# Graph layer with routed experts on one core: gate logits of the nodes stage computed with the gate weights stationary

## Chip, cores and metric

The kernel runs on one core of a Trainium2 chip. The metric is the device time of one execution in microseconds (us); below, TensorE is PE, VectorE DVE, ScalarE ACT and GpSimd POOL, as in the profile.

## What is computed

For 6250 nodes of 256 features and 100000 edges the reference computes, in f32, a neighbour mean with two linear maps, a linear attention over 8 heads, and then a feed-forward layer in which each node goes to one of 8 experts. What matters for the change is how the expert is chosen:

```python
xn = _layernorm(x, axis=-1)
x = x + _L0_gnn_ref(xn, ...) + _L0_mix_ref(xn[None], ...)[0]
h = _layernorm(x, axis=-1)
logits = h @ gate_w + gate_b            # (6250, 256) @ (256, 8)
probs = softmax(logits); idx = argmax(probs); prb = probs[idx]
pos = position of the node among those of its expert, in node order
kept = pos < C                          # C = 977
buf[idx, pos] = h                       # rows of each expert
hmid = relu(einsum('ecd,edf->ecf', buf, w1) + b1); ybuf = einsum('ecf,efd->ecd', hmid, w2) + b2
x = x + ybuf[idx, pos] * prb * kept
```

## The kernel before

The program has three stages in a row, each a block with a barrier behind it: `edges` (to about 1558 us of the trace), `nodes` (to about 1685 us) and `experts` (to the end). The change touches `nodes` alone.

`nodes` works on 49 blocks of 128 nodes (NB), in 7 batches of 7 blocks (NT, NQ). `XA` holds for each block a row part x1 and a part for its layer norm. Every engine runs the same loop over steps `n` and does in step `n` what belongs to block `n` minus a lag; semaphores tie the engines together, and on each engine the order is the written one.

- DVE completes x1 of block n (L1346), takes its statistics (L1352), and for a whole batch the variance (L1359), then after ACT's square root the scale and offset (L1340, L1342). Three pieces per step of the routing of an earlier batch follow (`route`, pieces 0 to 19, L1290 to L1334): bias, maximum, one-hot of the chosen expert, prefix counts, row index `sidx`.
- ACT, in step n: for the first block of a batch the square root (L1213); then the copy of the transposed block from PSUM to `ut` (L1220, lag GATE); then the normalization of the block after it (L1225, lag NORM = GATE - 1), and once per batch the exponential for the softmax (L1230). Square root and exponential each need their own table, and ACT_TABLE_LOAD rows show each load.
- PE, in step n: two transposes of the normalized block into `psU` (L1243), once per batch the two routing products with `ones` and `less` (L1248, L1249), and the gate product of the block before (L1257, lag GATE + 1). The transposed block is the stationary operand there (two halves of 128 x 128) and the gate weights `gw` move (8 columns), so logits arrive with nodes on partitions, 8 columns per block, in `psL`. An f32 matmul is two records in the trace, a transpose one.
- POOL scatters the 7 blocks of a batch to the experts' rows in DRAM (L1369) once `sidx` of the batch is ready. SP loads expert 0's weights and stores x1.

`ut` holds two blocks; ACT waits for the gate product of two blocks earlier before it writes a half. The routing of a batch starts one step after its last gate product; its lag is `ROUTE = GATE + NQ + 1`.

Of the kernel before, what the change touches and what calls it, by code (L numbers as in the profile page):

```python
# [6 lines left out]
ACT = mybir.ActivationFunctionType  # L7
AX = mybir.AxisListType
F32 = mybir.dt.float32
# [7 lines left out]
P = 128  # L17
N, D = 6250, 256
# [8 lines left out]
NX, F = 8, 1024  # L27
# [46 lines left out]
NQ = 7  # L74
# [55 lines left out]
def xcols(b):  # L130

    return ds(b * RW + XO, D)
# [45 lines left out]
def build_program(nc, x, src, dst, w1t, w2t, gb1, gb2, kw, kb, vw, vb, gate_w, gate_b, f1, fb1, f2, fb2, out):  # L178
# [4 lines left out]
    with ExitStack() as ctx:  # L183
# [24 lines left out]
        with ExitStack() as c2:  # L208

            k["XA"] = c2.enter_context(nc.sbuf_tensor("XA", [P, NB * RW], F32))  # L210
            with ExitStack() as c:
                edges(nc, c, k, dram, x, src, dst, w1t, w2t, gb1, gb2, kw, kb, vw, vb, gate_w, gate_b)
            with ExitStack() as c:
                nodes(nc, c, k, dram, f1, f2, fb2, out)
# [927 lines left out]
def nodes(nc, ctx, kk, dram, f1, f2, fb2, out):  # L1142
# [5 lines left out]
    def sb(name, shape, dt):  # L1148
        return ctx.enter_context(nc.sbuf_tensor(name, shape, dt))

    def sem(name):
        return ctx.enter_context(nc.semaphore(name))

    XA, ident, ones, eps, gw, gb = (kk[n] for n in ("XA", "ident", "ones", "eps", "gw", "gb"))
    bank = kk["psum"]
    psU, psL = bank[4:6], bank[6:8]
# [5 lines left out]
    nsd = sb("nsd", [P, NQ], F32)  # L1162
    nrs = sb("nrs", [P, NQ], F32)
    nmr = sb("nmr", [P, NQ], F32)
    ut = sb("ut", [P, 2 * D], F32)
    less = sb("less", [P, P], F32)
    seg = sb("seg", [P, LW], F32)
    carry = sb("carry", [P, NX], F32)
# [4 lines left out]
    s_x1, s_v, s_nv, s_ns, s_nr, s_x2, s_u, s_ut, s_lg = (sem(n) for n in (  # L1173
        "x1_ready", "node_steps", "x1_variance", "x1_std", "x1_scale", "x1_normal", "x1n_transposed", "x1n_t_copied",
        "logits"))
    s_mx, s_ex, s_oh, s_pf, s_rt, s_sl = (sem(n) for n in (
        "logit_max", "logit_exp", "expert_onehot", "expert_prefix", "prefix_read", "slots_ready"))
    s_sc, s_xo = sem("rows_scattered"), sem("x1_stored")
    block = ctx.enter_context(nc.Block())
    NT = NB // NQ  # L1180
    NORM, GATE = NQ + 1, NQ + 2
    ROUTE = GATE + NQ + 1
    STEPS = (NT - 1) * NQ + ROUTE + NQ

    def blk(n, lag):

        return n - lag if 0 <= n - lag < NB else None

    def batch(n, lag):

        return (n - lag) // NQ if (n - lag) % NQ == 0 and 0 <= n - lag < NB else None

    @block.sync
    def _(sp):
        def store(t, nb):
            sp.dma_start(out[t * NQ * P:(t * NQ + nb) * P, :].rearrange("(j p) d -> p j d", p=P),
                         xblocks(XA, t * NQ, nb)).then_inc(s_xo, 16)
        load_weights(sp, kk["w1_0"], kk["w2_0"], kk["b2_0"], f1, f2, fb2, 0, kk["s_w0"])
        for t in range(NT - 1):
            sp.wait_ge(s_x1, (t + 1) * NQ)  # L1200
            store(t, NQ)
        sp.wait_ge(s_x1, NB)
        store(NT - 1, NQ - 1)
        sp.dma_start(out[(NB - 1) * P:N, :], XA[0:LASTROWS, xcols(NB - 1)]).then_inc(s_xo, 16)
        sp.wait_ge(s_xo, 16 * (NT + 1))

    @block.scalar
    def _(act):
        for n in range(STEPS):
            t = batch(n, NORM)  # L1210
            if t is not None:
                act.wait_ge(s_nv, t + 1)
                act.activation(nsd[:, :], nmv[:, 1:2 * NQ:2], ACT.Sqrt, bias=eps[:, :]).then_inc(s_ns, 1)  # L1213
            m = blk(n, GATE)
            if m is not None:
                g = m % 2
                act.wait_ge(s_u, m + 1)
                if m >= 2:
                    act.wait_ge(s_lg, m - 1)
                act.activation(ut[:, g * D:(g + 1) * D], psU[g][:, 0:D], ACT.Copy).then_inc(s_ut, 1)  # L1220
            m = blk(n, NORM)
            if m is not None:
                if m % NQ == 0:
                    act.wait_ge(s_nr, m // NQ + 1)
                act.activation(XA[:, m * RW:m * RW + D], XA[:, xcols(m)], ACT.Identity, bias=nmr[:, m % NQ:m % NQ + 1],  # L1225
                               scale=nrs[:, m % NQ:m % NQ + 1]).then_inc(s_x2, 1)
            t = batch(n, ROUTE + 1)
            if t is not None:
                act.wait_ge(s_mx, t + 1)
                act.activation(r3[:, :], r3[:, :], ACT.Exp).then_inc(s_ex, 1)  # L1230

    @block.tensor
    def _(pe):
        for n in range(STEPS):
            m = blk(n, GATE)
            if m is not None:
                g = m % 2
                pe.wait_ge(s_x2, m + 1)
                if m >= 2:
                    pe.wait_ge(s_ut, m - 1)  # L1240
                o = m * RW
                for k in range(2):
                    ins = pe.transpose(psU[g][:, k * P:(k + 1) * P], XA[:, o + k * P:o + (k + 1) * P], ident[:, :])  # L1243
                ins.then_inc(s_u, 1)
            t = batch(n, ROUTE + 3)
            if t is not None:
                pe.wait_ge(s_oh, t + 1)
                pe.matmul(psL[t % 2][:, PT:PT + LW], ones[:, :], r1[:, :], start=True, stop=True)  # L1248
                pe.matmul(psL[t % 2][:, PD:PD + LW], less[:, :], r1[:, :], start=True, stop=True).then_inc(s_pf, 1)  # L1249
            m = blk(n, GATE + 1)  # L1250
            if m is not None:
                g, t, j = m % 2, m // NQ, m % NQ
                pe.wait_ge(s_ut, m + 1)
                if j == 0 and t >= 2:
                    pe.wait_ge(s_rt, t - 1)
                for k in range(2):
                    ins = pe.matmul(psL[t % 2][:, j * NX:(j + 1) * NX], ut[:, g * D + k * P:g * D + (k + 1) * P],  # L1257
                                    gw[:, k * NX:(k + 1) * NX], start=(k == 0), stop=(k == 1))
                ins.then_inc(s_lg, 1)

    @block.vector
    def _(v):
# [73 lines left out]
        for n in range(STEPS):  # L1336
# [12 lines left out]
            if m is not None:  # L1349
                v.wait_ge(s_x1, m + 1)  # L1350
                o = m % NQ * 6
                step(v.bn_stats(nst[:, o:o + 6], XA[:, xcols(m)]))  # L1352
            if n >= ROUTE and (n - ROUTE) // NQ < NT:
                for s in range(3):
                    route((n - ROUTE) // NQ, 3 * ((n - ROUTE) % NQ) + s)
            if batch(n + 1, NORM) is not None:
# [225 lines left out]
```

## Time and profile before

| | us |
|---|---|
| median of 3 runs (2149.88 to 2158.72) | 2154.21 |
| profiled execution, its own time | 2154.07 |
| its span in the trace | 2152.4 |
| nodes stage, first transposes (1567.12) to last (1657.78) | 90.66 |
| busy over the span: PE / PE weight loads | 1588.4 / 884.7 |
| busy over the span: DVE / ACT / POOL | 1393.3 / 723.0 / 1031.4 |

Starts are counted in us from the start of the span, so that a row's start tells where in the program it lies. The profiled execution lies 0.14 us under the median of the runs. PE busy counts matmul records, PEld weight loads beside them; PEclk is the clock granted to PE as a share of 2.4 GHz, so 0.50 is 1.2 GHz.

### The profile page before, as it was taken

How to read it: one execution, taken by the hardware profiler on the slowest of the kernel's cores; microseconds unless marked ns; L12 is line 12 of the kernel's file. 1: busy time of each engine (PE TensorE's matmuls, PEld its weight loads, DVE VectorE, ACT ScalarE, POOL GpSimd, SP SyncE). 2: the span in 40 equal slices, each digit the busy share in tenths (PEclk: the TensorE clock that was granted, in tenths of full speed). 3: DMA queues.
4: the chain of work that ended last, by engine and by line, in shares of the span. 5: the costliest groups of instructions: out<-in, count | busy, mean ns of one | idle time of the engine just before them, and what ended most of it. 6: DMA issues, size and time to landing. Idle time of an engine off the chain costs nothing. (4 is left out here: it accounts for less than half of the span.)

```text
span 2152.4 us, 27422 instructions
## 1 busy us (share of the span) xinstructions
PE 1588.4 (74%) x6551; PEld 884.7 (41%) x6551; DVE 1393.3 (65%) x4056; ACT 723.0 (34%) x2020; POOL 1031.4 (48%) x1021
## 2 busy tenths in 40 slices
PE   4666887766667777666655558788766599999997
PEld 3552332332223222222222224444366366666665
DVE  7568998888888878776665656555476144444444
ACT  3336996004667666400000001111055122222221
POOL 2001001777777776677777777777425111111111
PEclk9788999778999999855555557766555799999999
DMA  5117000333333333733333334444745422222200
GB/s 166 40 39 302 22 0 19 100 102 99 99 101 96 99 91 86 92 98 103 105 104 100 104 111 127 125 125 122 81 159 184 138 88 89 98 90 90 89 26 5
DMA packets 89176, 210.64 MB, mean 98 GB/s; under 512 B 20627, under 2 KB 49849, under 8 KB 86081
## 3 DMA queue, kind: packets, MB, share of 16 engines
q0 software_dynamic: 51888, 138.08, 24.1%
q1 hardware_dynamic: 35496, 70.56, 9.7%
q10 hardware_dynamic: 1680, 0.67, 0.2%
q8 instruction: 52, 0.85, 0.2%
q14 instruction: 60, 0.48, 0.1%
HBM read 163.98 MB, written 49.89 MB: 99 GB/s over the span
## 5 line engine op out<-in xcount | busy, mean ns | idle before, releaser
L872 DVE TENSOR_TENSOR XA<-XA,bank 128x257 f32 x880 | 369.3, 420 | 352.1 <-PE bank L627 323.4
L419 POOL DMA_INDIRECT G<-xn_parts,idx x440 | 445.4, 1012 | 296.3 <-DVE srcl L964 143.9
L500 ACT ACTIVATE LV<-LH,v 125x128 f16<-125x128 f16 x1490 | 449.8, 387 | 276.2 <-DVE LH L1035 264.9
L606 PE MATMUL bank<-HT,LV 125*128 125x488 f16 (+1 forms) x1600 | 393.3, 357 | 160.0 <-ACT LV L500 87.1
L419 POOL DMA_INDIRECT w<-xn_parts,idx x440 | 444.5, 1010 | 134.0 <-issue 134.0
L606 PEld LDWEIGHTS bank<-HT,LV 125*128 125x128 f16 x1600 | 121.3, 98 | 365.7 <-ACT LV L500 203.8
L1552 POOL DMA_INDIRECT out<-ob,tok x64 | 66.4, 1038 | 401.6 <-DVE ob L1538 398.9
L626 PE MATMUL bank<-G,S 128*128 128x257 f16 x440 | 151.3, 344 | 132.8 <-DMA G<-xn_parts,idx 105.9
L1476 PE MATMUL bank<-w,ht 128*117 128x256 f32 (+1 forms) x1024 | 223.7, 379 | 0.0
L1465 PE MATMUL bank<-xt,w 128*128 128x468 f32 (+1 forms) x512 | 215.0, 578 | 0.8 <-ACT xt L1490 0.8
L626 PE MATMUL bank<-w,S 128*128 128x257 f16 x440 | 150.5, 342 | 85.3 <-DMA w<-xn_parts,idx 64.4
L1476 PEld LDWEIGHTS bank<-w,ht 128*117 128x117 f32 (+1 forms) x1024 | 188.8, 186 | 30.5 <-issue 0.4
L1500 ACT ACTIVATE ht<-bank,b1c 128x468 f32<-128x468 f32 (+1 forms) x128 | 85.6, 669 | 333.6 <-PE bank L1465 333.6
L1529 DVE TENSOR_TENSOR y<-bank,b 128x256 f32<-128x256 f32 (+1 forms) x64 | 27.2, 425 | 234.4 <-PE bank L1476 234.4
L627 PE MATMUL bank<-G,S 128*128 128x256 f16 x440 | 155.4, 353 | 0.0
L627 PE MATMUL bank<-w,S 128*128 128x256 f16 x440 | 154.0, 350 | 0.0
L1040 DVE TENSOR_SCALAR HT<-iota_t,tf 125x488 f16<-125x488 f16 x448 | 150.9, 362 | 0.0
L626 PEld LDWEIGHTS bank<-G,S 128*128 128x128 f16 x440 | 46.9, 107 | 235.9 <-DMA G<-xn_parts,idx 176.6
L1465 PEld LDWEIGHTS bank<-xt,w 128*128 128x128 f32 x512 | 98.0, 192 | 109.1 <-issue 106.7
L851 DVE TENSOR_TENSOR S<-iota,srcl 128x1024 f16<-128x1024 f16 x110 | 134.0, 1218 | 2.2 <-issue 2.2
L626 PEld LDWEIGHTS bank<-w,S 128*128 128x128 f16 x440 | 46.6, 106 | 197.9 <-DMA w<-xn_parts,idx 134.6
L510 ACT ACTIVATE work<-work 128x768 f32<-128x768 f32 (+1 forms) x17 | 13.9, 818 | 317.9 <-DVE work L1071 317.9
(217 smaller groups left out, 2083.9 us busy)
## 6 DMA issues: line engine op xcount, KB each, us to landing
w<-f SPq DMA_DIRECT2D x16, 1024.0 KB, 7.5
expert_rows<-G SPq DMA_DIRECT2D x7, 2048.0 KB, 21.3
xb<-expert_rows SPq DMA_DIRECT2D x8, 1028.0 KB, 11.3
xb<-expert_rows SPq DMA_DIRECT2D x8, 939.7 KB
G<-xn_parts,idx POOLq DMA_INDIRECT x440, 2.8
w<-xn_parts,idx POOLq DMA_INDIRECT x440, 2.8
XA<-x SPq DMA_DIRECT2D x6, 1024.0 KB, 5.7
xn_parts<-G POOLq DMA_DIRECT2D x12, 512.0 KB, 3.7
```

What stands on the lines that cost most here:

```text
L419: pool.indirect_dma_start(g[:, o:o + 2 * D], None, tab, bass.IndirectOffsetOnAxis(ap=idx[:, t:t + 1], axis=0)).then_inc(s_g[t % RING], 16)
L500: ins = act.activation(LV[0:EP, (2 * q + n) * P:(2 * q + n + 1) * P], LH[0:EP, q * P:(q + 1) * P], ACT.Copy, scale=v[0:EP, ds(col, 1)])
L606: ins = pe.matmul(psV[n][:, 0:tiles], LV[0:EP, (2 * q + n) * P:(2 * q + n + 1) * P], HT[0:EP, q * TMAX:q * TMAX + tiles], start=False, sto ...
L626: pe.matmul(psA[t % AR][:, 0:AGW], lhs, g[:, o + D:o + 2 * D + 1], start=True, stop=True)
L627: pe.matmul(psA[t % AR][:, 0:D], lhs, g[:, o:o + D], start=False, stop=True, skip_group_check=True).then_inc(s_tile, 1)
L851: v.tensor_tensor(S[:, t % SR * P:(t % SR + SB) * P].rearrange("p (j n) -> p j n", n=P), iota_1[:, :].unsqueeze(1).to_broadcast([P, SB, P] ...
L872: v.tensor_tensor(XA[:, ds(o, AGW)], XA[:, ds(o, AGW)], psA[t % AR][:, 0:AGW], ALU.add).then_inc(s_ev, 1)
L1040: v.tensor_scalar(HT[0:EP, (q + j) * TMAX:(q + j) * TMAX + tiles], iota_t[0:EP, 0:tiles], tf[0:EP, k + j:k + j + 1], None, ALU.is_equal).t ...
L1465: ins = pe.matmul(psH[f % 2][:, 0:cols], w1[q][:, k * F + f * P:k * F + (f + 1) * P], xt[n % 2][:, k * TQ * P:k * TQ * P + cols], start=(k ...
L1476: ins = pe.matmul(psY[m % 2][0:rp, 0:D], ht[:, f * TQ * P + m * rp:f * TQ * P + (m + 1) * rp], w2[q][:, f * D:(f + 1) * D], start=(f == 0) ...
L1500: act.activation(ht[:, f * TQ * P:f * TQ * P + cols], psH[f % 2][:, 0:cols], ACT.Relu, bias=b1c[:, e * FT + f:e * FT + f + 1]).then_inc(s_ ...
L1552: pool.indirect_dma_start(out, bass.IndirectOffsetOnAxis(ap=tok[0:rp, s:s + 1], axis=0), ob[0:rp, s * D:(s + 1) * D], None, bounds_check=N ...
```

## The change

In the gate product the operands change places: `gw` (128 x 8 per half) is the stationary operand, and the transposed rows move, four blocks (512 columns) or three (384) at a time. The logits then lie with experts on partitions, 8 x 512 or 8 x 384, in two banks `psE`. ACT copies them to `le` in SBUF (a new step), and PE transposes them block by block, 128 x 8 each, into the columns of `psL` where they were before. `ut` grows from two blocks to two batches. The routing's lag grows by two steps. DVE's, POOL's and SP's instructions are the same.

```diff
--- before.py
+++ after.py
@@ -1162,7 +1162,11 @@
     nsd = sb("nsd", [P, NQ], F32)
     nrs = sb("nrs", [P, NQ], F32)
     nmr = sb("nmr", [P, NQ], F32)
-    ut = sb("ut", [P, 2 * D], F32)
+    NW = NQ * P
+    ut = sb("ut", [P, 2 * 2 * NW], F32)
+    le = sb("le", [NX, NW], F32)
+    psE = bank[2:4]
+    PARTS_OF = ((0, 4), (4, NQ))
     less = sb("less", [P, P], F32)
     seg = sb("seg", [P, LW], F32)
     carry = sb("carry", [P, NX], F32)
@@ -1173,18 +1177,27 @@
     s_x1, s_v, s_nv, s_ns, s_nr, s_x2, s_u, s_ut, s_lg = (sem(n) for n in (
         "x1_ready", "node_steps", "x1_variance", "x1_std", "x1_scale", "x1_normal", "x1n_transposed", "x1n_t_copied",
         "logits"))
+    s_lt, s_lc = sem("logits_t"), sem("logits_t_copied")
     s_mx, s_ex, s_oh, s_pf, s_rt, s_sl = (sem(n) for n in (
         "logit_max", "logit_exp", "expert_onehot", "expert_prefix", "prefix_read", "slots_ready"))
     s_sc, s_xo = sem("rows_scattered"), sem("x1_stored")
     block = ctx.enter_context(nc.Block())
     NT = NB // NQ
     NORM, GATE = NQ + 1, NQ + 2
-    ROUTE = GATE + NQ + 1
+    ROUTE = GATE + NQ + 3
     STEPS = (NT - 1) * NQ + ROUTE + NQ
 
     def blk(n, lag):
 
         return n - lag if 0 <= n - lag < NB else None
+
+    def part(n, lag):
+
+        m = blk(n, lag)
+        if m is not None:
+            for h, (j0, j1) in enumerate(PARTS_OF):
+                if m % NQ == j1 - 1:
+                    return m // NQ, h, j0, j1
 
     def batch(n, lag):
 
@@ -1215,9 +1228,17 @@
             if m is not None:
                 g = m % 2
                 act.wait_ge(s_u, m + 1)
-                if m >= 2:
-                    act.wait_ge(s_lg, m - 1)
-                act.activation(ut[:, g * D:(g + 1) * D], psU[g][:, 0:D], ACT.Copy).then_inc(s_ut, 1)
+                t, j = m // NQ, m % NQ
+                if t >= 2 and j == 0:
+                    act.wait_ge(s_lt, 2 * t - 2)
+                act.activation(ut[:, t % 2 * 2 * NW:(t % 2 + 1) * 2 * NW].rearrange("p (k w) -> p k w", k=2)[:, :, j * P:(j + 1) * P],
+                               psU[g][:, 0:D].rearrange("p (k w) -> p k w", k=2), ACT.Copy).then_inc(s_ut, 1)
+            if part(n, GATE + 2) is not None:
+                t, h, j0, j1 = part(n, GATE + 2)
+                act.wait_ge(s_lt, 2 * t + h + 1)
+                if t:
+                    act.wait_ge(s_lg, (t - 1) * NQ + j1)
+                act.activation(le[:, j0 * P:j1 * P], psE[h][0:NX, 0:(j1 - j0) * P], ACT.Copy).then_inc(s_lc, 1)
             m = blk(n, NORM)
             if m is not None:
                 if m % NQ == 0:
@@ -1247,16 +1268,24 @@
                 pe.wait_ge(s_oh, t + 1)
                 pe.matmul(psL[t % 2][:, PT:PT + LW], ones[:, :], r1[:, :], start=True, stop=True)
                 pe.matmul(psL[t % 2][:, PD:PD + LW], less[:, :], r1[:, :], start=True, stop=True).then_inc(s_pf, 1)
-            m = blk(n, GATE + 1)
-            if m is not None:
-                g, t, j = m % 2, m // NQ, m % NQ
-                pe.wait_ge(s_ut, m + 1)
-                if j == 0 and t >= 2:
+            if part(n, GATE + 3) is not None:
+                t, h, j0, j1 = part(n, GATE + 3)
+                pe.wait_ge(s_lc, 2 * t + h + 1)
+                if h == 0 and t >= 2:
                     pe.wait_ge(s_rt, t - 1)
+                for j in range(j0, j1):
+                    pe.transpose(psL[t % 2][:, j * NX:(j + 1) * NX], le[:, j * P:(j + 1) * P],
+                                 ident[0:NX, 0:NX]).then_inc(s_lg, 1)
+            if part(n, GATE + 1) is not None:
+                t, h, j0, j1 = part(n, GATE + 1)
+                pe.wait_ge(s_ut, t * NQ + j1)
+                if t:
+                    pe.wait_ge(s_lc, 2 * t + h - 1)
                 for k in range(2):
-                    ins = pe.matmul(psL[t % 2][:, j * NX:(j + 1) * NX], ut[:, g * D + k * P:g * D + (k + 1) * P],
-                                    gw[:, k * NX:(k + 1) * NX], start=(k == 0), stop=(k == 1))
-                ins.then_inc(s_lg, 1)
+                    o = (t % 2 * 2 + k) * NW
+                    ins = pe.matmul(psE[h][0:NX, 0:(j1 - j0) * P], gw[:, k * NX:(k + 1) * NX], ut[:, o + j0 * P:o + j1 * P],
+                                    start=(k == 0), stop=(k == 1))
+                ins.then_inc(s_lt, 1)
 
     @block.vector
     def _(v):
```

PE's order over one batch, in the middle of the stage. Before (`XA` is the normalized block, `route` the one-hot), a gate product follows each pair of transposes:

```order
L1243 MATMUL bank<-ident,XA 128x128 x2
L1248 MATMUL bank<-route,ones 128x56
L1249 MATMUL bank<-route,less 128x56
L1257 MATMUL bank<-gw,ut 128x8 x2
L1243 MATMUL bank<-ident,XA 128x128 x2
```

And in the changed kernel, from block 3 of a batch to block 4 of the next:

```order
L1264 MATMUL bank<-ident,XA 128x128 x4
L1286 MATMUL bank<-ut,gw 8x512 x2
L1264 MATMUL bank<-ident,XA 128x128 x4
L1269 MATMUL bank<-route,ones 128x56
L1270 MATMUL bank<-route,less 128x56
L1277 MATMUL bank<-ident,le 128x8 x4
L1264 MATMUL bank<-ident,XA 128x128 x2
L1286 MATMUL bank<-ut,gw 8x384 x2
L1264 MATMUL bank<-ident,XA 128x128 x4
L1277 MATMUL bank<-ident,le 128x8 x3
L1264 MATMUL bank<-ident,XA 128x128 x4
```

Seven small gate products per batch have become two wide ones, which stand between the transposes of blocks 4 and 5 and of blocks 0 and 1; the routing products have moved from the step of block 4 to that of block 6.

ACT's order around the exponential, with the semaphores each instruction waits for (`logits` is counted by the gate product before and by the small transposes in the changed kernel, `logits_t` by the wide product). Before:

```order
L1220 ACTIVATE ut<-bank 128x256 [waits logits,x1n_transposed]
L1225 ACTIVATE XA<-XA,nmr,nrs 128x256
L1230 ACT_TABLE_LOAD
L1230 ACTIVATE route<-route 128x56 [waits logit_max]
L1220 ACTIVATE ut<-bank 128x256 [waits logits,x1n_transposed]
```

And in the changed kernel, where the exponential comes in the step of block 4:

```order
L1251 ACT_TABLE_LOAD
L1251 ACTIVATE route<-route 128x56 [waits logit_max]
L1234 ACTIVATE ut<-bank 128x2x128 [waits x1n_transposed]
L1241 ACTIVATE le<-bank 8x512 [waits logits,logits_t]
L1246 ACTIVATE XA<-XA,nmr,nrs 128x256
L1226 ACT_TABLE_LOAD
L1226 ACTIVATE nsd<-nmv,eps 128x7 [waits x1_variance]
L1234 ACTIVATE ut<-bank 128x2x128 [waits x1n_transposed]
```

The copy to `le` stands between the copy of a transposed block and the normalization of the next.

## Rows read from the trace of the kernel before

**Rows 1.** One stretch: length; busy of PE, PEld, DVE, ACT, POOL; PEclk; DMA.
```profile
1567.12:1657.78 90.66, 67.93 (x308) 63.68 (x308) 59.32 (x259) 58.41 (x119) 34.50 (x35) 0.50 0.46 164
```

**Rows 2.** Timeline (start us, duration us, engine, line, operation) of one plain step.
```profile
1570.42 0.69 PE L1243 MATMUL bank<-ident,XA 128*128 128x128 f32 x2 [0.31 <-ACT XA L1225]
...
1570.90 0.86 PE L1257 MATMUL bank<-gw,ut 128*128 128x8 f32 x4
1571.14 0.38 ACT L1220 ACTIVATE ut<-bank 128x256 f32<-128x256 f32 x1 [0.78 <-PE bank L1243]
1571.42 0.59 ACT L1225 ACTIVATE XA<-XA,nmr,nrs 128x256 f32<-128x256 f32 x1
...
1572.07 0.69 PE L1243 MATMUL bank<-ident,XA 128*128 128x128 f32 x2 [0.31 <-ACT XA L1225]
```

**Rows 3.** Waits between 1567 and 1658 us: total, times, longest.
```profile
PE bank L1243 <- ACT XA L1225: 33.4, 43, 10.7
```

**Rows 4.** Timeline of the step with ACT's exponential.
```profile
1597.22 1.28 ACT L1230 ACT_TABLE_LOAD   x1
...
1597.26 0.69 PE L1243 MATMUL bank<-ident,XA 128*128 128x128 f32 x2 [0.31 <-ACT XA L1225]
...
1598.67 0.36 ACT L1220 ACTIVATE ut<-bank 128x256 f32<-128x256 f32 x1
...
1599.58 0.69 PE L1243 MATMUL bank<-ident,XA 128*128 128x128 f32 x2 [0.98 <-ACT XA L1225]
```

**Rows 5.** Timeline: transpose pairs after the routing products and around the square root.
```profile
1601.63 0.67 PE L1243 MATMUL bank<-ident,XA 128*128 128x128 f32 x2
...
1603.26 0.69 PE L1243 MATMUL bank<-ident,XA 128*128 128x128 f32 x2 [0.31 <-ACT XA L1225]
...
1605.94 0.69 PE L1243 MATMUL bank<-ident,XA 128*128 128x128 f32 x2 [1.34 <-ACT XA L1225]
```

**Rows 6.** Timeline of weight loads in the first hidden products of the experts stage.
```profile
1695.30 0.34 PEld L1465 LDWEIGHTS bank<-xt,w 128*128 128x128 f32 x1 [0.52 <-issue]
1696.15 0.34 PEld L1465 LDWEIGHTS bank<-xt,w 128*128 128x128 f32 x1 [0.52 <-issue]
...
1698.88 0.19 PEld L1465 LDWEIGHTS bank<-xt,w 128*128 128x128 f32 x1 [0.24 <-issue]
1699.31 0.19 PEld L1465 LDWEIGHTS bank<-xt,w 128*128 128x128 f32 x1 [0.24 <-issue]
```

**Rows 7.** Groups by line and form, 1694 to 1710 us: ACT copy from PSUM.
```profile
L1490 ACT ACTIVATE xt<-bank 128x512 f32<-128x512 f32 x1 | 0.6, 597 | 0.2 <-PE bank L1451 0.2
```

**Rows 8.** Timeline: last transposes, last routings and last scatters of the nodes stage.
```profile
1657.78 0.69 PE L1243 MATMUL bank<-ident,XA 128*128 128x128 f32 x2 [0.31 <-ACT XA L1225]
...
1658.22 0.17 DVE L1334 TENSOR_SCALAR sidx<-rnode 128x7 int32<-128x7 f32 x1
...
1659.20 0.98 POOL L1369 DMA_INDIRECT expert_rows<-XA,sidx  x1 [2.54 <-DVE sidx L1334]
1660.02 0.22 DVE L1290 TENSOR_TENSOR route<-bank,gb 128x56 f32<-128x56 f32 x1 [1.62 <-PE bank L1257]
...
1662.87 0.26 DVE L1310 COPY route<-bank 128x56 f32<-128x56 f32 x1 [0.91 <-PE bank L1249]
...
1665.79 0.17 DVE L1334 TENSOR_SCALAR sidx<-rnode 128x7 int32<-128x7 f32 x1
...
1675.95 1.59 POOL L1369 DMA_INDIRECT expert_rows<-XA,sidx  x1 [0.30 <-issue]
```

**Rows 9.** Busy time in two stretches of the edges stage (columns as in rows 1).
```profile
1490.00:1495.00 5.00, 2.80 (x13) 1.10 (x12) 3.13 (x9) 0.69 (x2) 3.78 (x5) 0.84 0.35 107
1495.00:1500.00 5.00, 4.80 (x15) 3.00 (x16) 1.62 (x5) 0.00 (x0) 3.78 (x5) 0.50 0.45 131
```

**Rows 10.** Timeline: a pair of f32 transposes in the edges stage, half and full clock.
```profile
1413.99 0.63 PE L701 MATMUL bank<-ident,work 128*128 128x128 f32 x2
...
1423.07 0.38 PE L701 MATMUL bank<-ident,work 128*128 128x128 f32 x2
```

## The prediction

> **What bounds the kernel.** The profile's rows of busy time first: PE is the busiest engine, but over a program of three stages that says little about `nodes`. In the nodes stage, from the first pair of transposes to the last, 90.66 us pass and no engine is full: PE shows 67.9, DVE 59.3, ACT 58.4, and the granted clock is 0.50, which is 1.2 GHz [rows 1]. So the timeline comes next. A plain step is a ring of two engines [rows 2]: the transposes start at 1570.42, ACT copies the result at 1571.14 (0.72 later), normalizes the next block at 1571.42 (0.28 later), and the next transposes start at 1572.07 (0.65 later). That is 1.65 us per block, with PE idle for 0.31 at the end of it. The gate product of the block before starts 0.48 after the transposes and takes 0.86: it lies wholly beside ACT's two instructions. The waits say the same in total: 33.4 us of PE waiting for ACT's normalization, of which 10.7 lie before the first block [rows 3].
>
> Three steps per batch are longer. With the exponential and its table load on ACT a step takes 2.32 (1597.26 to 1599.58), 0.67 more [rows 4]. The step in which PE also has the two routing products takes 2.05 (1599.58 to 1601.63), 0.40 more. The step with the square root and its table takes 2.68 (1603.26 to 1605.94), 1.03 more [rows 5]. From block 0 to block 48 there are 48 steps, 6 exponentials, 6 routings and 5 square roots that load a table (the first finds its table there): 79.2 + 4.0 + 2.4 + 5.2 = 90.8, against the 90.66 of the trace. So the stage is understood as this ring, and I cost the change by it. Behind it come the last routing, POOL's last scatters, the barrier, and the experts, which start on the scattered rows: a delay of the last scatter moves the end by as much.
>
> **Removed: seven gate products per batch.** Each was hidden, with 0.31 us of idle PE behind it. Taking it away saves nothing in a plain step; it saves only in the step with the routing products, below.
>
> **Added: two wide products per batch.** A wide product is two f32 matmuls, four records. The trace has no product with 8 stationary columns. The nearest rows on the side of the moving operand are the experts' 128 x 512 f32 products: at half clock one record follows another every 0.85 us (1695.30, 1696.15), at full clock every 0.43 (1698.88, 1699.31) [rows 6]. The nearest on the side of little work are the gate products, 0.86 / 4 = 0.21 per record [rows 2]. I take 0.85, since the moving columns and the type are the same there, and keep 0.21 for the range. The Trainium skill (TensorE: Matmul & The Clock Gate, "Step-by-step: what each phase is for") says that streaming costs one cycle per moving column, however much of the array the weights fill, which speaks against this change: 8 of 128 columns are used. By that rule the wide product costs the full price, as in my sum; by 0.21 per record the forecast would be the first rival's.
>
> At 0.85 the product for four blocks lasts 4 x 0.853 = 3.41 us and the one for three (384 columns) 2.56. PE does its work in order, so the transposes of the next block stand behind it though their input has long been ready. From the transposes of block 4 to those of block 5 it is 0.48 + 3.41 = 3.89 in place of 1.65: **+2.24**, seven times. From block 0 to block 1 of the next batch it is 0.48 + 2.56 = 3.04: **+1.39**, six times before block 48. Together 15.7 + 8.3 = 24.0 us. PE's total time hardly changes (7 x 0.86 = 6.0 against 5.97 per batch); what changes is that it came in slices that fitted the gap, and now comes in pieces that don't.
>
> **Added: ACT's copy to `le`,** between the copy of a transposed block and the normalization, so on the ring. A 128 x 512 copy from PSUM takes 0.597 [rows 7], a 128 x 256 one 0.38, and the next instruction follows the latter after 0.28 [rows 2]. So 512 columns hold ACT for 0.28 + 0.22 = 0.50 and 384 for 0.39; that only 8 partitions are read I count at nothing. 7 x 0.50 + 6 x 0.39 = **+5.8**. Were it hidden, nothing: a low end.
>
> **Added: 49 small transposes.** Four or three records of 0.21 or less, in the steps of blocks 6 and 2. That of block 6 has 2.68 us for the square root, and PE needs there the transposes, the routing products and four records, which is what took 2.05 before. Nothing on the path, as long as the square root covers it; without that cover 0.40 per batch.
>
> **Moved: exponential and routing products.** The exponential now stands in the step of block 4, where PE is busy for 3.89. ACT is through with copy, normalization, table load and exponential at about 0.72 + 0.28 + 0.60 + 1.28 + 0.15 = 3.0, so it is hidden: -0.67 six times, **-4.0**. The routing products go beneath the square root: -0.40 six times, **-2.4**. DVE gets its inputs one step after the logits as before, and the steps are longer, so nothing new waits for DVE. SP and POOL's instructions are the same; POOL has 9 us of scatters per batch and a batch of 17 us, so it waits more.
>
> Block 48 then comes 24.0 + 5.8 - 6.4 = **23.4 us later**, a batch taking 17.1 in place of 13.6.
>
> **The end of the stage.** Before, the second last `sidx` was done at 1658.39, 0.61 after the last transposes, POOL began 0.81 later, and 14 scatters, 1.29 apart, ended at 1677.54, 19.8 after the last transposes [rows 8]. Now the routing products of the second last batch stand behind the last transposes; their result is there about 1.4 later, and the pieces behind it take 3.1 (1662.87 to 1665.96), so POOL begins 1.4 + 3.1 + 0.8 = 5.3 after the last transposes and ends 18.3 later, at 23.7: **+3.9**. The last batch's own logits come late too (wide product, copy and small transposes: about 6.0 after the last transposes instead of 2.2), with 6 us of routing 12.0, and POOL wants them at 5.3 + 9.0 = 14.3: covered.
>
> **Sum:** 23.4 + 3.9 = 27.3 on the profiled execution's 2154.07 gives 2181.4 us. That execution is 0.14 from the median, so the forecast for the median is the same, 1.3% slower.
>
> **Rivals.** *First, the wide products are cheap* (0.21 per record, or the clock at their side): 0.48 + 0.85 fits the gap of 1.65. Then exponentials are not hidden, the routing still is, the copies and the end remain: 5.8 - 2.4 + 3.9 = +7.3, 2161.4. Half the price, 0.43 per record, gives 1.3 more (0.54 and 0.12 at each wide product of four, less the hidden 0.67, and 0.11 at each of three): 2162.7. For it: no row shows a narrow stationary operand. Against it: every streaming row goes by its moving columns. Chance 0.09.
>
> *Second, PE's clock rises and stays up,* the rival on the other side. In this stage PE so far streams little per step; 3.4 us of unbroken streaming is new. What a rise gives: a pair of transposes goes from 0.63 to 0.38 in the edges stage [rows 10], so 0.69 here to about 0.42, and the ring from 1.65 to 1.39: 48 x 0.26 = -12.5. Wide products at 0.43 per record make steps of 2.0 and 1.6, +0.6 seven times and +0.2 six times over 1.39, exponentials stick out by 0.3, six times, in place of 0.67: +3.3. With +5.8, -2.4 and +3.4 at the end it is -2.4: 2151.7, not slower. It decides from the point where the clock is held through the 5 to 6 us between two wide products. Against it: in the edges stage the clock was 0.84 in a stretch with 2.80 of 5 us of PE work and was at 0.50 in the next, with 4.80 of 5 [rows 9]; between wide products PE would have some 2 of 5. A rise for one or two steps behind some of the wide products is likelier: 0.27 per pair of transposes, up to 4 us over the stage, inside the range. The Trainium skill (same page, "What's actually happening") says that the throttle is the default state and activity releases it; by that rule alone this rival would win, and the time would be the 2151.7 above. The trace agrees with the release (the spacing falls from 0.85 to 0.43 in the experts' dense products [rows 6]), and shows the fall as well [rows 9]. Chance 0.06.
>
> *Third, covers fail:* exponential or routing not hidden, +6.4 at most: 2187.8. It would show as ACT or DVE waits at block 5 or 6. Chance 0.08.
>
> **How the numbers follow.** Forecast 0.77, first rival 0.09, second 0.06, third 0.08. A difference under 0.5% (10.8 us) can't be told from no change here. Slower: 0.77 + 0.08 + a little, 0.86; same holds most of the first two rivals, 0.12; faster 0.02. The range: below, the forecast less the hidden copies (5.8), a partial rise (4) and measurement (the three runs lie within 9 us), about 2167; above, the third rival and 2 us of tail, 2190. The cheap products, at 2161 to 2163, stay just outside.
>
> **What would show it.** Wide product records at L1286 spaced 0.85 and 0.64 us; PE gaps of 3.9 and 3.0 between transposes at blocks 4 to 5 and 0 to 1; waits of ACT for PE at L1234 up, of PE for ACT down; last transposes at about 1681; PEclk 0.50 throughout; last scatter's end 23.7 behind them; experts unchanged in length. Spacings near 0.2 or PEclk at 1.00 in the stage would prove the sum wrong, and so would a batch much off 17.1 us.

## The result and the profile after

Median 2182.30 us (2179.83 to 2186.64, 4 runs) against 2154.86 for the kernel before, measured beside it; ratio 1.0129, 95% interval 1.0111 to 1.0147. That is 27.4 us slower; the forecast was 2181.4. The profiled execution is the slowest of the four, 4.3 above their median. First the page of the changed kernel: span, busy time (PE, PEld, DVE, ACT, POOL) and the clock in 40 slices.

```profile
span 2185.0 us, 27236 instructions
...
PE 1604.1 (73%) x6460; PEld 849.7 (39%) x6460; DVE 1393.6 (64%) x4056; ACT 729.9 (33%) x2034; POOL 1039.9 (48%) x1021
...
PEclk9788999678999999855555557675565699999999
```

PE is busy 15.7 us longer over the program and PEld 35 us less; neither says where 27 us went. The timeline does. One batch in the middle of the stage (start, duration, engine, line), from block 0 to block 0 of the next batch:

```profile
1604.29 0.69 PE L1264 MATMUL bank<-ident,XA 128*128 128x128 f32 x2 [0.74 <-ACT XA L1246]
1604.91 2.73 PE L1286 MATMUL bank<-ut,gw 128*8 128x384 f32 x4
...
1607.57 0.29 PEld L1264 LDWEIGHTS bank<-ident,XA 128*128 128x128 f32 x2 [1.28 <-issue]
...
1608.51 0.46 ACT L1241 ACTIVATE le<-bank 8x384 f32<-8x384 f32 x1
1608.88 0.58 ACT L1246 ACTIVATE XA<-XA,nmr,nrs 128x256 f32<-128x256 f32 x1
...
1609.52 0.44 PE L1264 MATMUL bank<-ident,XA 128*128 128x128 f32 x2 [1.32 <-ACT XA L1246]
1609.89 0.35 PE L1277 MATMUL bank<-ident,le 8*128 8x8 f32 x3
...
1610.93 0.44 PE L1264 MATMUL bank<-ident,XA 128*128 128x128 f32 x2 [0.69 <-ACT XA L1246]
...
1612.32 0.69 PE L1264 MATMUL bank<-ident,XA 128*128 128x128 f32 x2 [0.96 <-ACT XA L1246]
1612.94 3.58 PE L1286 MATMUL bank<-ut,gw 128*8 128x512 f32 x4
...
1613.94 1.28 ACT L1251 ACT_TABLE_LOAD   x1
...
1616.45 0.69 PE L1264 MATMUL bank<-ident,XA 128*128 128x128 f32 x2
...
1617.46 0.57 ACT L1241 ACTIVATE le<-bank 8x512 f32<-8x512 f32 x1
1617.94 0.58 ACT L1246 ACTIVATE XA<-XA,nmr,nrs 128x256 f32<-128x256 f32 x1
...
1618.58 0.69 PE L1264 MATMUL bank<-ident,XA 128*128 128x128 f32 x2 [1.43 <-ACT XA L1246]
...
1621.26 0.69 PE L1264 MATMUL bank<-ident,XA 128*128 128x128 f32 x2 [0.74 <-ACT XA L1246]
```

The transposes (L1264) start at 1604.29, 1607.57, 1609.52, 1610.93, 1612.32, 1616.45, 1618.58 and 1621.26. The wide product of three blocks (2.73) makes the first step 3.28 us, that of four (3.58) the fifth 4.13; no ACT row keeps PE waiting there, and the exponential's table load (1613.94) lies beneath the latter. The copy to `le` at 1617.46 makes the sixth 2.13, that at 1608.51 the second 1.95, and the square root's step is 2.68 as in [rows 5]. A batch takes 16.97 in place of 13.6.

Busy time in the whole stage, in one stretch behind its first product of four, and in three stretches of that batch (columns as in rows 1):

```profile
core 0: us, PE busy (x) PEld busy (x) DVE busy (x) ACT busy (x) POOL busy (x), PEclk, DMA share, GB/s
1573.44:1686.69 113.25, 77.25 (x211) 26.68 (x211) 58.01 (x250) 64.60 (x132) 34.92 (x35) 0.61 0.38 131
1584.00:1587.40 3.40, 1.39 (x9) 0.72 (x8) 1.15 (x5) 2.41 (x6) 0.00 (x0) 0.98 0.00 0
1604.60:1608.00 3.40, 3.40 (x8) 0.66 (x6) 3.06 (x14) 0.87 (x2) 0.00 (x0) 0.50 0.01 2
1608.00:1611.40 3.40, 1.35 (x9) 0.66 (x7) 2.97 (x12) 2.11 (x5) 1.04 (x1) 1.00 0.00 0
1611.40:1614.80 3.40, 2.48 (x5) 0.66 (x6) 1.92 (x7) 2.61 (x5) 2.72 (x3) 0.50 0.87 303
```

From 1608.0 the granted clock is 1.00 for 3.4 us, behind a stretch in which PE was busy throughout; there the transposes take 0.44 instead of 0.69 and the steps 1.40 instead of 1.65. In the stage this comes seven times: once behind the first product of four blocks (from 1584.0), then behind each of the six products of three. Behind the other products of four it doesn't come, though there too PE is busy without a break, from 1612.32 to 1617.14 in the batch above; why, the runs leave open. The stage's mean clock is 0.61 where it was 0.50 [rows 1].

The end of the stage:

```profile
1686.69 0.69 PE L1264 MATMUL bank<-ident,XA 128*128 128x128 f32 x2 [1.43 <-ACT XA L1246]
...
1690.76 0.17 DVE L1363 TENSOR_SCALAR sidx<-rnode 128x7 int32<-128x7 f32 x1
...
1691.73 0.98 POOL L1398 DMA_INDIRECT expert_rows<-XA,sidx  x1 [7.89 <-DVE sidx L1363]
1691.86 0.48 PE L1277 MATMUL bank<-ident,le 8*128 8x8 f32 x3 [0.57 <-ACT le L1241]
...
1698.33 0.17 DVE L1363 TENSOR_SCALAR sidx<-rnode 128x7 int32<-128x7 f32 x1
...
1708.51 1.59 POOL L1398 DMA_INDIRECT expert_rows<-XA,sidx  x1 [0.30 <-issue]
```

The last scatter ends at 1710.10, 23.4 behind the last transposes; before it was 19.8 [rows 8]. The two profiled spans differ by 32.6 us: 6.3 of it lie ahead of the stage (first transposes at 1573.44 instead of 1567.12, which the change doesn't touch), 22.6 between first and last transposes (113.25 against 90.66), 3.6 in the end of the stage, and nothing behind it. The 6.3 are scatter between executions: in the profiles of this study the stage begins between 1562.2 and 1573.4. The medians' 27.4 compare with 22.6 + 3.6 = 26.2.

### The profile page after: what moved, and what is told of

Read it like the earlier page. It is cut to its first block and busy times, and to the rows that moved or that the text cites. A ratio compares the mean times of both kernels' runs of the same rounds, so it can differ in the third digit from the quotient of the medians.

```text
span 2185.0 us, 27236 instructions
## 1 busy us (share of the span) xinstructions
PE 1604.1 (73%) x6460; PEld 849.7 (39%) x6460; DVE 1393.6 (64%) x4056; ACT 729.9 (33%) x2034; POOL 1039.9 (48%) x1021
## 5 line engine op out<-in xcount | busy, mean ns | idle before, releaser
L419 POOL DMA_INDIRECT w<-xn_parts,idx x440 | 451.3, 1026 | 134.1 <-issue 134.1
## 6 DMA issues: line engine op xcount, KB each, us to landing
expert_rows<-G SPq DMA_DIRECT2D x7, 2048.0 KB, 21.3
```

What stands on the lines that cost most here:

```text
L419: pool.indirect_dma_start(g[:, o:o + 2 * D], None, tab, bass.IndirectOffsetOnAxis(ap=idx[:, t:t + 1], axis=0)).then_inc(s_g[t % RING], 16)
```

## The experiments

Times are medians, each against the kernel before measured beside it. "S" is first to last transposes (before 90.7, changed kernel 113.25). A profiled execution's S is more exact than its time, because the start of the stage drops out.

| run | edit | time - before | S | batch |
|---|---|---|---|---|
| changed kernel | | +27.4 | 113.3 | 17.0 |
| e1 | copy to `le` behind the normalization | +24.4 | 112.0 | 17.0 |
| e2 | products of 2, 2, 2, 1 blocks | +17.7 | 105.5 | 16.35 |
| e6 | products of 1 block | +6.2 | 94.6 | 14.2 |
| e3 | before, routing lag + 2 | +0.7 | 88.4 | 13.3 |
| e4 | before, transposes a step later | -18.1 | 71.4 | 11.4 |
| e7 | e4, routing lag + 1 | -16.4 | 71.0 | 11.2 |
| e5 | changed, transposes a step later | -7.5 | 84.0 | 13.7 |
| e8 | changed, weights padded to 128 columns | +25.1 | 109.9 | 15.7 to 16.9 |
| e9, e10 | padded to 32, 64 (one run each) | +27.1, +21.3 | 112.5, 113.3 | 16.9, 17.0 |

**e1, the copy behind the normalization.**

```diff
-            if part(n, GATE + 2) is not None:
...
-                act.activation(le[:, j0 * P:j1 * P], psE[h][0:NX, 0:(j1 - j0) * P], ACT.Copy).then_inc(s_lc, 1)
             m = blk(n, NORM)
...
+            if part(n, GATE + 2) is not None:
...
+                act.activation(le[:, j0 * P:j1 * P], psE[h][0:NX, 0:(j1 - j0) * P], ACT.Copy).then_inc(s_lc, 1)
```

> The changed kernel with ACT's copy to le moved behind the normalization of the next block, so that it lies beside PE's transposes. Theory (ring: the copy is on the path for 0.48 us seven times and 0.37 six times): first to last transposes 113.3 less 5.6 = about 107.7 us, batch 16.2 instead of 17.0, time 5 to 6 us under the changed kernel's, about 2177. Rival (the loss is the wide products alone and the copy hides behind them): batch 17.0, no difference. Rival (ACT's total work counts): no difference either, since the copy is still made.

```profile
1606.75 3.58 PE L1286 MATMUL bank<-ut,gw 128*8 128x512 f32 x4
...
1610.26 0.47 PE L1264 MATMUL bank<-ident,XA 128*128 128x128 f32 x2
...
1611.54 0.57 ACT L1247 ACTIVATE le<-bank 8x512 f32<-8x512 f32 x1
...
1611.69 0.44 PE L1264 MATMUL bank<-ident,XA 128*128 128x128 f32 x2 [0.96 <-ACT XA L1240]
...
1612.13 1.28 ACT L1226 ACT_TABLE_LOAD   x1
...
1614.84 0.69 PE L1264 MATMUL bank<-ident,XA 128*128 128x128 f32 x2 [1.99 <-ACT XA L1240]
```

Half a miss. Behind the product of four blocks the step is 1.43 (1610.26 to 1611.69) instead of 2.13: 0.48 of that is the copy, which is off the path there, and 0.22 a rise of the clock (transposes of 0.47 and 0.44). But ACT's next work is the square root with its table load, which now starts later, and the step behind is 3.15 instead of 2.68 (1611.69 to 1614.84): 0.47 comes back. Only the other copy is gained, 0.3 to 0.4 per batch; and the clock's rise fell on other blocks here (the transposes of blocks 2 to 4 take 1.65 us steps again), which took back 0.3 of it. The batch is 17.0, as the rival said, but not for its reason: each copy that sits on the path costs what was predicted, and this one had moved in front of another instruction on the path.

**e2 and e6, shorter products** (the first added line is e2's, the second e6's; the semaphore counts and the PSUM bank of each product follow from it and are not shown).

```diff
-    PARTS_OF = ((0, 4), (4, NQ))
+    PARTS_OF = ((0, 2), (2, 4), (4, 6), (6, NQ))
+    PARTS_OF = tuple((j, j + 1) for j in range(NQ))
```

> The changed kernel with the gate products over 2, 2, 2 and 1 blocks instead of 4 and 3: the moving columns are the same in sum, the pieces shorter, and there are four copies to le per batch. Theory (a piece costs what it sticks out of the gap in the ring): a product of 256 columns x 4 records is 1.71 us, so transposes come 2.4 us apart there; one of 128 columns is hidden; with copies of 0.28, 0.28, 0.28 and 0.17 on the path and one product in the step of the square root and the routing products (about 3.4 us) a batch takes 16.1 us, first to last transposes about 107.5, time about 2177. Rival (PE's work in sum decides): as the changed kernel, 2182, or more by the two added copies and their waits, 2185.

> The changed kernel with one gate product, one copy and one small transpose per block, the weights stationary. Theory: a product of 128 moving columns is 4 x 0.21 us and fits the gap, so no step is 3 or 4 us long; the copy of 8 x 128 is on the ring, about 0.2 per block; a batch takes 14.6 us, first to last transposes about 98, time about 2165. Rival (every product with stationary gate weights loses something beyond its moving columns): steps above 2.0 us, first to last transposes above 105, 2172 or more.

The plainest piece of e2, a product of two blocks and the transposes behind it:

```profile
1614.54 1.88 PE L1287 MATMUL bank<-ut,gw 128*8 128x256 f32 x4
...
1616.35 0.69 PE L1265 MATMUL bank<-ident,XA 128*128 128x128 f32 x2
...
1618.26 0.69 PE L1265 MATMUL bank<-ident,XA 128*128 128x128 f32 x2 [1.22 <-ACT XA L1247]
```

From these transposes to the next is 1.91, with the copy to `le`; the step with the product itself, from 1613.72, is 2.63, of which 0.20 is a small transpose that stands ahead of the product. The expectation, 2.4, had left those out. A batch takes 16.35 us in e2 (16.1 expected) and 14.2 in e6 (14.6); e2 has a shorter S than expected partly because the clock was up for 10 us early in the stage. The moving columns of a batch are the same in all three kernels, 896, yet S falls from 113 to 105.5 to 94.6 as the pieces get shorter. With parts of one, five steps per batch are 1.80 us, 0.15 over the 1.65 of before, and the exponential's is 2.48, 0.16 over its 2.32: that is the copy of 8 x 128. The square root's step is 2.68 as before, and no step is longer by a product. So it is not PE's work in sum, nor the weights' being stationary, that costs, but a product that doesn't fit in the gap. e6 is still 6 us slower than before: nothing has been gained that could pay for copy, small transposes and the later routing.

**e3, the routing's lag alone.**

```diff
-    ROUTE = GATE + NQ + 1
+    ROUTE = GATE + NQ + 3
```

> The kernel before with the routing's lag two steps longer, as the changed kernel has it, and nothing else. Theory: the routing products fall beneath the square root, -0.40 six times, the exponential costs its 0.67 as before, so first to last transposes 90.7 - 2.4 = 88.3 us; behind the last transposes the last scatter ends 23.4 instead of 19.8 us later, +3.6 to +3.9; together +1.3 us, about 2156. Rival (the two terms belong to the wide products, not to the lag): no difference in either stretch.

S is 88.39, 2.3 shorter, and the last scatter starts at 1678.90, 21.8 behind the last transposes (1657.08) against 18.2: +3.6. Both terms are there without any wide product. Together they are +1.4 in the trace, too little for the medians (2154.18 against 2153.47).

**e4, e7 and e5, the ring opened.** ACT normalizes two blocks ahead, so that transposes and normalization no longer alternate; the lower pair of lines is in e7 alone.

```diff
-    NORM, GATE = NQ + 1, NQ + 2
+    NORM, GATE = NQ + 1, NQ + 3
-    ROUTE = GATE + NQ + 1
+    ROUTE = GATE + NQ + 2
```

> The kernel before with the transposes one step later (GATE one larger), so that ACT normalizes two blocks ahead and PE's transposes no longer wait for the normalization just made. Theory (a ring of two engines, neither full): a plain step falls from 1.65 to PE's own 1.3 us, a batch from 13.6 to 10 or 11, first to last transposes from 90.7 to about 72; POOL's scatters, 1.29 each, then come near their own bound, so the time falls by 15 to 19 us to about 2137. Rival (PE or ACT is the bound by its work, or the clock's level is): step 1.65 as before, no difference.

> The kernel before with the open ring and the routing one step later still. In the fourth run one step per batch took 4.3 us, with PE waiting 2 us for DVE's one-hot in front of the routing products. Theory: that wait falls by the 1.2 us of a step, so a batch falls from 11.4 to about 10.3, first to last transposes from 71.4 to 65 us, but POOL's 49 scatters (63 us) begin one step later and set the end, so the time stays within 3 us of the fourth run's 2135. Rival (DVE is simply late by its own work): the step stays at 4.3.

> The changed kernel with the transposes one step later (GATE one larger), as in the fourth run for the kernel before. Theory (a wide product costs only what sticks out of ACT's and PE's ring): plain steps fall from 1.65 to about 1.0, but the steps behind the wide products stay 4.1 and 3.3 us, since they are PE's own work; a batch takes 12.5 to 13.5 instead of 17.0, first to last transposes about 88 us, time about 2157, so about the kernel before, and some 20 us above the kernel before with the same edit (2135). Rival (with the ring open the wide products are hidden): batch about 10 to 11 us as there, time 2137.

In e4, before and behind the routing products:

```profile
1596.24 0.67 PE L1243 MATMUL bank<-ident,XA 128*128 128x128 f32 x2
...
1597.42 0.67 PE L1243 MATMUL bank<-ident,XA 128*128 128x128 f32 x2
...
1598.59 0.67 PE L1243 MATMUL bank<-ident,XA 128*128 128x128 f32 x2
...
1601.16 0.68 PE L1248 MATMUL bank<-route,ones 128*128 128x56 f32 x2 [1.90 <-DVE route L1302]
...
1602.89 0.67 PE L1243 MATMUL bank<-ident,XA 128*128 128x128 f32 x2
```

Plain steps are 1.17 us instead of 1.65, at the same clock of 0.50 and with the same instructions: the stage before was bound by the alternation of PE and ACT. Ratio 0.9926 (0.9903 to 0.9950); **e4 and e7 are faster than both kernels,** than the one before by 18 and 16 us. What remains is one step of 4.3 us per batch with PE waiting for DVE's one-hot. e7 did not shorten it to 3.1 as I had expected (3.98 to 4.02): The rival on record, that DVE is late by its own work, is nearer. In e7's trace DVE waits for other engines only 5.5 of the 45 us from 1591 on, which fits it, but no run shows it. The last scatter starts at 1655.7 and 1655.6.

e5 came out better than expected: about the time of the kernel before was forecast, -7.5 measured (ratio 0.9965, 0.9947 to 0.9983). Its executions lie between 2137.16 and 2152.40, and the profiled one is the slowest of them. Behind the products the steps are still 3.28 and, with the clock up, 2.19; the clock is at 0.74 in the mean, up for 6.8 us of each 13.7. A step of 5.2 waits for the one-hot. With the ring open, the wide products still leave S 12.5 us longer than the kernel before with the same edit.

**e8 to e10, stationary columns.** `gx` is `gw` padded with zeros.

```diff
-                    ins = pe.matmul(psE[h][0:NX, 0:(j1 - j0) * P], gw[:, k * NX:(k + 1) * NX], ut[:, o + j0 * P:o + j1 * P],
+                    ins = pe.matmul(psE[h][:, 0:(j1 - j0) * P], gx[:, k * P:(k + 1) * P], ut[:, o + j0 * P:o + j1 * P],
```

> The changed kernel with the gate weights padded by zeros to 128 stationary columns, so that the product writes 128 partitions, of which 8 are read. Theory (a product is paid by its moving columns, whatever the weights fill): records 0.853 us apart as with 8 columns, steps 4.13 and 3.28 unchanged, time 2182 as the changed kernel. Rival (8 columns are cheaper than 128, so that the price of 0.85 was only reached by chance): records further apart than 0.853, or a longer gap in front of the product. For the clock: if the rise behind the three-block product depends on the columns filled, it comes more often or for longer here, and steps of 1.40 us instead of 1.65 show it.

> The changed kernel with the gate weights padded by zeros to 32 stationary columns. With 8 columns the steps behind the wide products are 4.13 and 3.28 us and no weight load runs ahead of the product's records or of the transposes behind it; with 128 columns they are 3.85 and 3.05 and the loads do run ahead. Theory (any load narrower than the array stays in its place in the order): steps 4.13 and 3.28 as with 8 columns. Rival (the 8 columns are special, by their being fewer than 32, the next load goes ahead again): 3.9 and 3.05 as with 128.

> The same with 64 stationary columns. Theory (any load narrower than the array stays in its place): steps of about 4.1 and 3.3 us. Rival (from some width on the loads run ahead as with 128): 3.9 and 3.05 us; together with the run of 32 columns this says between which widths it changes.

Weight loads at a wide product of four blocks, first in the changed kernel (8 columns), then with 128:

```profile
1612.32 0.28 PEld L1264 LDWEIGHTS bank<-ident,XA 128*128 128x128 f32 x2 [1.20 <-ACT XA L1246]
1612.94 0.10 PEld L1286 LDWEIGHTS bank<-ut,gw 128*8 128x8 f32 x2 [0.33 <-issue]
1613.76 0.14 PEld L1286 LDWEIGHTS bank<-ut,gw 128*8 128x8 f32 x1 [0.72 <-issue]
1614.61 0.14 PEld L1286 LDWEIGHTS bank<-ut,gw 128*8 128x8 f32 x1 [0.71 <-issue]
1616.45 0.29 PEld L1264 LDWEIGHTS bank<-ident,XA 128*128 128x128 f32 x2 [1.70 <-issue]
```

```profile
1622.89 0.29 PEld L1265 LDWEIGHTS bank<-ident,XA 128*128 128x128 f32 x2 [1.36 <-ACT XA L1247]
1623.17 0.55 PEld L1287 LDWEIGHTS bank<-ut,gx 128*128 128x128 f32 x2
1624.23 0.33 PEld L1287 LDWEIGHTS bank<-ut,gx 128*128 128x128 f32 x1 [0.52 <-issue]
1625.09 0.33 PEld L1287 LDWEIGHTS bank<-ut,gx 128*128 128x128 f32 x1 [0.52 <-issue]
1625.94 0.23 PEld L1265 LDWEIGHTS bank<-ident,XA 128*128 128x128 f32 x1 [0.52 <-issue]
```

The records are 0.85 apart in both, so streaming goes by the moving columns. The steps, expected unchanged with 128, were not. With 128 columns the first load of the product comes 0.28 behind the transposes' own (1623.17) and the load of the next transposes 0.85 behind the product's last (1625.94), beside the product. With 8 columns the first comes 0.62 behind (1612.94) and the next transposes' load waits for the product's end (1616.45). The steps are 3.90 and 3.04 with 128 columns at half clock, 4.17 and 3.3 with 32, 4.23 and 3.2 with 64, 4.13 and 3.28 with 8. Sixteen times the weights are 0.24 us faster per product.

Inside the product the narrow loads are not late. Each of the four records has its load, the second follows the first at once (x2 at 1612.94), and those at 1613.76 and 1614.61 are issued beside the record ahead of their own. So the expectation of e9, that with 8 columns no load runs ahead, had read too much into these rows: late are only the loads where the shape of the weights changes. Padding to 128 takes away the narrow weights and the change of shape together, and 32 and 64 columns keep both, so which of the two counts is open. A hint at the change is the small transposes' load, 128 columns of 8 rows:

```profile
1619.27 0.55 PEld L1270 LDWEIGHTS bank<-route,less 128*128 128x128 f32 x2
1619.36 0.63 PE L1270 MATMUL bank<-route,less 128*128 128x56 f32 x2
1619.92 0.50 PEld L1277 LDWEIGHTS bank<-ident,le 8*128 8x128 f32 x4
```

It comes when the product before it is all but over (1619.99), 0.10 after the loads before it were done.

The times of e9 and e10 are of single runs and decide nothing between them; their steps do. Nor did the clock follow the columns filled, as e8's expectation had asked: its mean over S is 0.61, 0.64, 0.69 and 0.62 with 8, 32, 64 and 128 columns.

## Why the prediction was right, and where it was not

- **The ring of ACT and PE** as the bound, and a wide product's cost as what sticks out of it: right, shown by e4 (steps 1.17 with the alternation gone) and by the order e6, e2, changed kernel.
- **Price of a wide product**, +2.24 and +1.39: mis-sized. Measured +2.48 and +1.63, 0.24 more each, 3.1 us over 13 products. The duration per column was right; what failed is the 0.48 between transposes and product, taken from a product with 128 stationary columns, and the next load taken for hidden. With `gw` 8 columns wide both loads are late; e8, with 128, has the 3.90 and 3.04 against the 3.89 and 3.04 of the forecast.
- **The copy**, 0.50 and 0.39: measured 0.48 (2.13 - 1.65) and 0.37 (1608.51 to 1608.88). Right in size and place.
- **Exponential and routing products hidden**, -6.4: right; the steps of 4.13 and 2.68 hold them, and e3 shows the routing's part alone (-2.3).
- **The clock** at 0.50 throughout: wrong. It rose seven times. Behind a product of three that gives two steps of 1.40 and saves about 0.55, six times, and the first rise saves 0.5: 3.8 us in the stage. I had this as a part of the second rival, inside the range, but not in the sum. The rival itself, a clock that stays up, did not come.
- **The end of the stage**, +3.9: measured +3.6, and e3 shows that it is the routing's lag, not the products.
- **The sum:** 23.4 to the last transposes, measured 22.6. With the measured terms it is 24.0 + 3.1 + 5.6 - 6.4 - 3.8 = 22.5. That the forecast came so close is in part luck: two errors of 3.1 and 3.8 us had opposite signs.

The first rival fell with the spacing of 0.85, the third with the 2.68 and the hidden exponential. The Trainium skill (TensorE: Matmul & The Clock Gate, "Step-by-step: what each phase is for") says that a matmul streams one moving column per cycle. The traces agree that the moving columns alone set the spacing of records, 0.85 us for 512 with 8 and with 128 stationary columns; but 0.853 us at 1.2 GHz are two cycles per column and f32 record. The same section of the Trainium skill says that weight loads are pulled ahead of running matmuls where the row groups don't conflict or the load goes to the background weight buffer; e8 shows loads beside the record before them for 128 columns, and with 8, 32 and 64 the traces show it inside the product but not at its two ends.

## What to carry to other kernels

Ask of a product not how much of the array it fills but what its engine keeps waiting: seven pieces of 0.86 us in the gaps of a ring were free, two of 2.6 and 3.4 with the same sum cost 27 us (seven times 2.48 and six times 1.63). If two engines alternate and neither is full, work taken out of one's idle time gains nothing; breaking the alternation did here (one constant, -18 us). A step moved off the path can push back the next one that is on it.

## What the runs showed of the hardware

With 8, 32 or 64 f32 stationary columns in the wide product, its first load came only behind the transposes before it, and the load of the transposes behind it only at the product's end; with 128 both ran ahead. In the changed kernel the difference is 0.24 us per product at 1.2 GHz. Whether the width counts or the change of shape between neighbours, the runs don't separate. In the changed kernel the clock rose to 2.4 GHz for 3.4 us at a time behind transposes and product in one unbroken stretch, though 8 of 128 columns were filled, but not behind every such stretch, and f32 transposes went from 0.69 to 0.44 per pair with it. With parts of one it rose twice in the stage, before the change never.
